# The second attention of a vision tower kernel: score products on 64 rows, subtraction on VectorE, division per query

### What does this kernel compute?

```python
q = (h @ wq.T).reshape(Bx, Tx, NH, HD).transpose(0, 2, 1, 3)
k = (h @ wk.T).reshape(Bx, Tx, NKV, HD).transpose(0, 2, 1, 3)
v = (h @ wv.T).reshape(Bx, Tx, NKV, HD).transpose(0, 2, 1, 3)
...
k = jnp.repeat(k, NREP, axis=1)
v = jnp.repeat(v, NREP, axis=1)
scores = jnp.einsum('bhtd,bhsd->bhts', q, k) / jnp.sqrt(jnp.float32(HD))
scores = jnp.where(causal[None, None], scores, jnp.float32(-1e+30))
att = jax.nn.softmax(scores, axis=-1)
y = jnp.einsum('bhts,bhsd->bhtd', att, v).transpose(0, 2, 1, 3).reshape(Bx, Tx, Cx)
x = x + y @ wo.T
```

### What does the change do?

The score products of a pair's two images use only the 64 rows of their image, so four masked copies of the keys are made and not eight. VectorE subtracts the maximum while it moves the scores to SBUF, and ScalarE exponentiates a whole tile in one instruction, without a bias or a sum. The values get a 17th column of ones for each head, so that the value product, now with the weights stationary and queries as output rows, gives the sums too; VectorE divides its result, which TensorE turns back before the projection, now one product. The order on each engine is by pair-steps `k`. On all engines the loop over rounds is unrolled, and the last round prepares no next one. Cut to its core:

```diff
+        c[16 * h:16 * h + 16, C_HK + h % NH] = HD ** -0.5
+        c[16 * h:16 * h + 16, C_ONE + h] = 1.0
...
-        wtok = both("wtok", [TC, NT, 72])
+        wtok = both("wtok", [TC, NT, 40])
+        va = both("va", [128, 2 * PAIRS, 2 * NH, HV])
+        tails = both("tails", [128, 2 * QA])
+        rc = both("rc", [128, 4 * NH])
...
-            with sp.Fori(1, ROUNDS) as r:
+            for r in range(1, ROUNDS):
...
                 def values_out(st):
                     act.wait_ge(s_v2.sem, s_v2.at(r, 1, st))
-                    A(vt[st][:, 0:PAIRS, :].rearrange("q i e -> q (i e)"), PS[:, 4 * st, :], ACT.Copy)
-                    A(vt[st][0:QB, PAIRS:, :].rearrange("q i e -> q (i e)"), PS[0:QB, 4 * st + 1, :],
-                      ACT.Copy).then_inc(s_v2e.sem, 1)
-
-                def mask_k(hf, st):
+                    A(va[st][:, 0:PAIRS, :, 0:HD].rearrange("q i h e -> q (i h) e"),
+                      PS[:, 4 * st, :].rearrange("q (n e) -> q n e", e=HD), ACT.Copy)
+                    A(va[st][0:QB, PAIRS:, :, 0:HD].rearrange("q i h e -> q (i h) e"),
+                      PS[0:QB, 4 * st + 1, :].rearrange("q (n e) -> q n e", e=HD), ACT.Copy).then_inc(s_v2e.sem, 1)
+
+                def mask_k(st):
 
                     act.wait_ge(s_rq[1].sem, s_rq[1].at(r, 2, st))
-                    h = NH * hf
-                    A(first(km[st][:, h]), first(k2[st][:, :]), ACT.Copy, scale=cst[:, C_HM + h:C_HM + h + 1]).then_inc(s_km.sem, 1)
+                    A(first(km[st][:, 0]), first(k2[st][:, :]), ACT.Copy, scale=cst[:, C_HK:C_HK + 1]).then_inc(s_km.sem, 1)
 
                 values_out(0)
-                mask_k(0, 0)
+                mask_k(0)
                 values_out(1)
-                mask_k(0, 1)
-                mask_k(1, 0)
-                mask_k(1, 1)
-
-                def attn2_exp(w):
-
-                    st, u = w % 2, w // 2
-                    b, p, e = PS[:, 4 * st + u % 2], pw[st][u % 2], ex[st][:, u % 2]
-                    act.wait_ge(s_m2.sem, s_m2.at(r, w + 1))
-                    if w >= 4:
-                        act.wait_ge(s_t2.sem, s_t2.at(r, w - 3))
-                        act.wait_ge(s_i2.sem, s_i2.at(r, w - 3))
-                    if u % KINDS < 2:
-                        for h in range(NH):
-                            t = slice(h * QA, (h + 1) * QA)
-                            last = A(p[:, t], b[:, t], ACT.Exp, bias=e[:, 0, h:h + 1], accum_out=e[:, 1, h:h + 1])
+                mask_k(1)
+
+                def attn2_exp(k, kind):
+
+                    st = k % 2
+                    if kind < 2:
+                        act.wait_ge(s_sub.sem, s_sub.at(r, 2 * k + kind + 1))
+                        A(pw[st][kind], pw[st][kind], ACT.Exp).then_inc(s_ex.sem, 1)
                     else:
-                        last = A(p[:, 0:S], b[:, 0:S], ACT.Exp, bias=e[:, 0, 0:1], accum_out=e[:, 1, 0:1])
-                    last.then_inc(s_e2.sem, 1)
-
-                def attn2_out(w):
-
-                    st, u = w % 2, w // 2
-                    act.wait_ge(s_t2.sem, s_t2.at(r, w + 1))
-                    if w >= 2:
-                        act.wait_ge(s_o2.sem, s_o2.at(r, w - 1))
-                    b = PS[:, 4 * st + 2]
-                    if u % KINDS < 2:
-                        A(pt[st][:, :], b, ACT.Copy).then_inc(s_pt2.sem, 1)
+                        act.wait_ge(s_mx.sem, s_mx.at(r, KINDS * k + 3))
+                        A(pw[st][0][:, 0:S], PS[:, 4 * st, 0:S], ACT.Exp, bias=mx[st][:, 8:9]).then_inc(s_ex.sem, 1)
+
+                def attn2_out(k, kind):
+
+                    st = k % 2
+                    act.wait_ge(s_tr2.sem, s_tr2.at(r, KINDS * k + kind + 1))
+                    if kind < 2:
+                        A(pt[st][:, :], PS[:, 4 * st + 2, :], ACT.Copy).then_inc(s_pt2.sem, 1)
                     else:
-                        A(pt[st][:, 0:QA], b[:, 0:QA], ACT.Copy)
-                        A(pt[st][0:QB, QA:2 * QA], b[0:QB, QA:2 * QA], ACT.Copy).then_inc(s_pt2.sem, 1)
-
-                for w in range(2 * U2):
-                    attn2_exp(w)
-                    if w >= 2:
-                        attn2_out(w - 2)
-                attn2_out(2 * U2 - 2)
-                attn2_out(2 * U2 - 1)
+                        A(tails[st][:, :], PS[:, 4 * st + 2, 0:2 * QA], ACT.Copy).then_inc(s_pt2.sem, 1)
+
+                for k in range(2 * PAIRS + 1):
+                    if k:
+                        attn2_out(k - 1, 1)
+                        attn2_out(k - 1, 2)
+                    if k < 2 * PAIRS:
+                        attn2_exp(k, 0)
+                        attn2_out(k, 0)
+                        attn2_exp(k, 1)
+                        attn2_exp(k, 2)
...
-                for hf in range(2):
-                    for st in range(2):
-                        dve.wait_ge(s_rq[1].sem, s_rq[1].at(r, 2, st))
-                        for h in range(NH * hf + 1, NH * hf + NH):
-                            V.tensor_scalar(first(km[st][:, h]), first(k2[st][:, :]), cst[:, C_HM + h:C_HM + h + 1], None,
-                                            ALU.mult).then_inc(s_kd.sem, 1)
-
-                def attn2_max(w):
-
-                    st, u = w % 2, w // 2
-                    b, e = PS[:, 4 * st + u % 2], ex[st][:, u % 2]
-                    dve.wait_ge(s_s2.sem, s_s2.at(r, w + 1))
-                    if w >= 4:
-                        dve.wait_ge(s_e2.sem, s_e2.at(r, w - 3))
-                    if u % KINDS < 2:
-                        V.tensor_reduce(e[:, 0, :], b.rearrange("q (h t) -> q h t", h=NH), AX.X, ALU.max, negate=True).then_inc(s_m2.sem, 1)
+                for st in range(2):
+                    dve.wait_ge(s_rq[1].sem, s_rq[1].at(r, 2, st))
+                    for h in range(1, NH):
+                        V.tensor_scalar(first(km[st][:, h]), first(k2[st][:, :]), cst[:, C_HK + h:C_HK + h + 1], None,
+                                        ALU.mult).then_inc(s_kd.sem, 1)
+
+                def heads(ap):
+                    return ap.rearrange("q (h t) -> q h t", h=NH)
+
+                def attn2_max(k, kind):
+
+                    st = k % 2
+                    if kind < 2:
+                        dve.wait_ge(s_pr.sem, s_pr.at(r, 2 * k + kind + 1))
+                        V.tensor_reduce(mx[st][:, NH * kind:NH * (kind + 1)], heads(PS[:, 4 * st + kind, :]), AX.X, ALU.max,
+                                        negate=True).then_inc(s_mx.sem, 1)
                     else:
-                        V.tensor_reduce(e[:, 0, 0:1], b[:, 0:S], AX.X, ALU.max, negate=True).then_inc(s_m2.sem, 1)
-
-                def attn2_weights(w):
-
-                    st, u = w % 2, w // 2
-                    p, e = pw[st][u % 2], ex[st][:, u % 2]
-                    n = NH if u % KINDS < 2 else 1
-                    dve.wait_ge(s_e2.sem, s_e2.at(r, w + 1))
-                    V.reciprocal(e[:, 2, 0:n], e[:, 1, 0:n]).then_inc(s_i2.sem, 1)
-                    dve.wait_ge(s_i2.sem, s_i2.at(r, w + 1))
-                    if n > 1:
-                        v = p.rearrange("q (h t) -> q h t", h=NH)
-                        V.tensor_tensor(v, v, e[:, 2, :].unsqueeze(2).broadcast_to([128, NH, QA]), ALU.mult).then_inc(s_n2.sem, 1)
-                    else:
-                        V.tensor_scalar(p[:, 0:S], p[:, 0:S], e[:, 2, 0:1], None, ALU.mult).then_inc(s_n2.sem, 1)
-
-                def attn2_values(w):
-
-                    st, i = w % 2, w // 2 // KINDS
-                    n = 2 * i + st
-                    dve.wait_ge(s_o2.sem, s_o2.at(r, w + 1))
-                    if i >= 1:
-                        dve.wait_ge(s_at.sem, s_at.at(r, n - 1))
-                    V.tensor_copy(on[st], PS[:, 4 * st + 3, 0:2 * S]).then_inc(s_on.sem, 1)
-
-                def residual(w):
-                    st, i = w % 2, w // 2 // KINDS
-                    dve.wait_ge(s_at.sem, s_at.at(r, 2 * i + st + 1))
+                        dve.wait_ge(s_tl.sem, s_tl.at(r, k + 1))
+                        V.tensor_reduce(mx[st][:, 8:9], PS[:, 4 * st, 0:S], AX.X, ALU.max, negate=True).then_inc(s_mx.sem, 1)
+
+                def attn2_less(k, kind):
+
+                    st = k % 2
+                    dve.wait_ge(s_mx.sem, s_mx.at(r, KINDS * k + kind + 1))
+                    V.tensor_tensor(heads(pw[st][kind]), heads(PS[:, 4 * st + kind, :]),
+                                    mx[st][:, NH * kind:NH * (kind + 1)].unsqueeze(2).broadcast_to([128, NH, QA]),
+                                    ALU.add).then_inc(s_sub.sem, 1)
+
+                def attn2_norm(k):
+
+                    st = k % 2
+                    o = PS[:, 4 * st + 3, 0:4 * NH * HV].rearrange("q (h e) -> q h e", e=HV)
+                    dve.wait_ge(s_vo.sem, s_vo.at(r, KINDS * k + 3))
+                    V.reciprocal(rc[st][:, :], o[:, :, HD]).then_inc(s_nr.sem, 1)
+                    dve.wait_ge(s_nr.sem, s_nr.at(r, KINDS * k + 1))
```

(254 more changed lines are left out.)

4 lines of the change are left out of this document (removed).

### Where does the old version spend its time?

How to read it: one execution, slowest core, us unless ns; L and a number is a source line. 1 busy time by engine, 2 the same in 40 slices (tenths; PEclk the granted TensorE clock), 3 DMA queues, 4 the chain that set the end, 5 groups by cost and what they waited for, 6 DMA issues and landing times.

```text
span 1051.1 us, 19779 instructions
## 1 busy us (share of the span) xinstructions
PE 914.6 (87%) x5998; PEld 644.3 (61%) x5998; DVE 755.2 (72%) x1672; ACT 530.5 (50%) x1686; POOL 226.3 (22%) x255
## 2 busy tenths in 40 slices
PE   3958998999795899899989589989998858998997
PEld 3635456877663555687765354667776535557775
DVE  7776755889468665599936866569993678547997
ACT  5723765544271466554437058655444615656443
POOL 8044001222005300122200630012220143002221
PEclk9978998999896989899979699989998969987999
DMA  5000000000100000000010000000001000000000
GB/s 173 1 1 1 1 1 1 2 1 13 38 2 0 1 1 2 1 1 2 13 38 2 0 1 1 2 1 1 13 1 38 1 1 1 2 1 1 2 12 13
DMA packets 12025, 10.12 MB, mean 10 GB/s; under 512 B 10048, under 2 KB 10304, under 8 KB 11904
## 3 DMA queue, kind: packets, MB, share of 16 engines
q1 hardware_dynamic: 11904, 8.67, 3.0%
HBM read 6.31 MB, written 2.36 MB: 8 GB/s over the span
## 4 chain that ended last, share of the span: by engine, by line
PE 72%; DVE 17%; issue 5%; ACT 5%; POOL 1%; DVEq 0%; DMA 0%
PE PS L1381 9%; PE PS L1368 5%; PE PS L1372 5%; PE PS L1373 4%; PE PS L1369 4%; PE PS L1242 4%; DVE km L856 4%; PE PS L1275 3%; PE PS L1257 3%; PE PS L1288 3%; DVE km L887 3%; PE PS L1135 2%; PE PS L1179 2%; PE PS L1100 2%; PE PS L1278 2%
## 5 line engine op out<-in xcount | busy, mean ns | idle before, releaser
L700 ACT ACTIVATE sg<-PS 128x384 f32<-128x384 f32 x264 | 129.2, 491 | 162.0 <-PE PS L1369 154.7
L1039 DVE TENSOR_TENSOR tg<-sg,PS 128x384 f32<-128x384 f32 x264 | 143.2, 547 | 13.7 <-ACT sg L700 10.3
L490 POOL TENSOR_TENSOR km<-tg,km 128x384 f32<-128x384 f32 x88 | 90.4, 1027 | 286.6 <-DVE tg L1039 233.3
L1048 DVE TENSOR_TENSOR km<-tg,km 128x384 f32<-128x384 f32 x176 | 116.1, 660 | 9.3 <-ACT km L694 3.4
L1381 PE MATMUL PS<-km,w2t 128*64 128x192 f32 x1056 | 105.3, 335 | 2.0 <-DVE km L1048 2.0
L1368 PE MATMUL PS<-xs,w1h 128*128 128x384 f32 x264 | 101.8, 386 | 0.0
L641 ACT ACTIVATE t<-PS,ex 128x128 f32<-128x128 f32 x256 | 89.5, 361 | 23.4 <-DVE ex L898 23.4
L1372 PE MATMUL PS<-xs,w3h 128*128 128x384 f32 x264 | 96.3, 365 | 1.4 <-DVE tg L1039 1.4
L1373 PE MATMUL PS<-xs,w3l 128*128 128x384 f32 x264 | 90.6, 343 | 0.0
L1369 PE MATMUL PS<-xs,w1l 128*128 128x384 f32 x264 | 90.5, 343 | 0.0
L1381 PEld LDWEIGHTS PS<-km,w2t 128*64 128x64 f32 x1056 | 68.0, 136 | 30.9 <-issue 19.9
(11 more groups left out here) (199 smaller groups left out, 2015.8 us busy)
## 6 DMA issues: line engine op xcount, KB each, us to landing
img<-in_x_dram SPq DMA_DIRECT2D x20, 144.0 KB, 3.2
out_dram<-ot SPq DMA_DIRECT2D x16, 144.0 KB, 2.5
km<-in_up_dram SPq DMA_DIRECT2D x2, 704.0 KB, 8.2
wt<-in_small_dram SPq DMA_DIRECT2D x1, 704.0 KB, 6.8
cst<-in_consts_dram SPq DMA_DIRECT2D x1, 544.0 KB, 5.3
w2t<-in_down_dram SPq DMA_DIRECT2D x1, 352.0 KB, 9.3
km<-in_small_dram SPq DMA_DIRECT2D x1, 192.0 KB, 5.2
km<-in_experts_dram SPq DMA_DIRECT2D x1, 64.0 KB, 6.5
```

What stands on the lines that cost most here:

```text
L490: nc.gpsimd.tensor_tensor(hh[:, n % HH], tg[:, n % 3], wbs[:, c % 2], ALU.mult).then_inc(s_hp.sem, 1)
L700: A(sg[:, n % 2], PS[:, n % 2, 0:CW], ACT.Silu).then_inc(s_sg.sem, 1)
L1039: V.tensor_tensor(tg[:, n % 3], sg[:, n % 2], PS[:, 2 + n % 2, 0:CW], ALU.mult).then_inc(s_tg.sem, 1)
L1048: V.tensor_tensor(hh[:, n % HH], tg[:, n % 3], wbs[:, c % 2], ALU.mult).then_inc(s_hd.sem, 1)
```

### How fast was the old version?

| | before |
|---|---|
| median of the timed runs | 1054.13 us |
| the profiled execution | 1052.88 us |
| its span | 1051.1 us |
| PE busy | 914.6 us (87%) |
| DVE busy | 755.2 us (72%) |
| ACT busy | 530.5 us (50%) |
| POOL busy | 226.3 us (22%) |
| mean granted TensorE clock | 0.902 |

### What did the forecast say?

The prediction took TensorE to bound the second attention and summed 1054 + 32 (attention) - 13 (boundaries) - 8 (waits on constants) = 1065 us. As half-row overlap may be fuller, it chose 1061 us, range 1033 to 1086.

### Faster or slower?

Change in run time: +1.4%.

The changed kernel takes 1068.6 us (median of four, 1064.7 to 1075.2) against 1054.5 us (median of four), a ratio of 1.014 with a 95% interval of 1.0086 to 1.0195: slower by about 14 us. The profiled execution has a span of 1067.8 us, against 1051.1 before.

The account below looks back on a forecast made before the run.

Parts of the forecast that it names:

- TensorE bounds the second attention, and its work per step hardly changes: Second attention, once in each of four rounds: TensorE hardly waits between pair-steps; work stays near 7.0 us a step.
- New waits for VectorE's division lengthen each step to 8.1 us: Second attention: TensorE idles 0.7 us before turning results and 0.4 before the projection, so 8.1 us a step.
- Plus 8 us a round, 32 in all: Second attention: longer steps, with filling and draining alike and masking halved, add 8 us per round, 32 in all.
- Straight rounds give 13 us at the boundaries and 8 elsewhere: Round boundaries: unrolling removes 4.36 us of issue three times, minus 13; waits on constants may save some 8 more.
- The 8 us guessed for waits on constants: Unrolled rounds: waits on constants instead of register values may save some 8 us, a guess from small issue gaps.
- The halved masking saves 1.4 us a round: Masking of the keys in the second attention: it halves, from 2.85 us to 1.4.
- A lighter ScalarE buys nothing: Second attention: ScalarE gets much lighter, which gains no time, as it isn't on the path.

Follow-up runs that it names:

- the one with the short maximum: The changed kernel, but VectorE takes the second image's maximum over the first 8 of 128 keys of each head: 1074.57 us, ratio 1.0164.

### Why the forecast of 1061 us was nearly right, and by which steps it wasn't

The forecast was 1061 us, slower, with a range of 1033 to 1086; measured were 1068.6 us, 14 us (1.4%) slower than before. The change is two, and they pull apart: with the rounds unrolled alone the kernel took 1024.0 us, 3.1% less than the kernel before beside it, and the new attention costs about 4.6% on top of that. By these ratios both terms were forecast too small, the gain at 21 us where it is 33 and the loss at 32 where it is 48, and the loss has in part another cause than the one forecast. That the sum came within 8 us is in good part luck.

**The main cause of the slowdown is TensorE's clock.** The new attention's value products stream 17 columns each behind a load of 128 columns of weights, and TensorE was granted 0.81 to 0.89 in the second attention, where before it had 0.91 to 0.95. With nothing changed but those products, made to stream 136 columns each (all into the same place, which leaves out the heads' separate results), the granted clock was 0.98 to 1.00 and the kernel took 1038.3 us, 3% less than the changed kernel, although it did more work. The new attention's stretches are 31 us longer than the old ones in the profile, and 26 of these went away with it (300.9 to 275.1 us; the old attention takes 270.1). Outside them it took 6 us less too (766.9 to 761.1 us); most of this lies in the stage ahead of the fourth attention, 86.7 against 79.9 us at granted clocks of 0.80 and 0.87, and whether the value products have a part in that is not shown.

**The second cause is waiting, and less work paid for it.** TensorE is idle 43 us in the four new attentions, against 19 before. With wide value products the 43 stay, but its busy time there is 232 us, against 251 before, so that at a clock of 0.98 to 1.00 the new attention is only 5 us longer than the old one was at 0.91 to 0.95. No run took this new idle time away as a whole; swapping two pairs of calls in TensorE's order brought it from 43 to 37 us.

Step by step:

- *TensorE bounds the second attention, and its work per step hardly changes.* Right. A step at full clock went from 7.0 us to 7.41, of which about 0.66 us is idle, so the work fell a little. The value products were forecast at 2.3 us for sixteen passes and took 1.86 in the chain at full clock (0.80 and 1.06 us for eight each); the two half-row score products were forecast to overlap to 1.3 us and took 1.06 us.
- *New waits for VectorE's division lengthen each step to 8.1 us.* The waits came, smaller than forecast, and the number was met by the clock: the steps of round two average 8.07 us, but as steps of 7.41 us at full clock and of about 9 us at the lower clock. The forecast saw 1.1 us of idle time a step; it is 0.66, 0.48 of it before the turning back. Swapping TensorE's order, so that it works while VectorE divides, shortened a step by 0.17 us. With 0.5 us of a maximum taken from VectorE in the midst of that chain a step at full clock still took 7.41 us, as the turning back on TensorE, 0.45 us, took its place.
- *Plus 8 us a round, 32 in all.* The profile has plus 6.2 to 6.5 us in three rounds and 11.8 in the first, 30.8 in all. What was not in the forecast is the clock; it also makes the difference between the first round (0.81) and the others (0.88 and 0.89), as the idle time is the same in all.
- *Straight rounds give 13 us at the boundaries and 8 elsewhere.* Right in its direction. The kernel with only this took 33 us less by its ratio of 0.969, and 19 us less in the profiled execution, which was 10 us above its median. The term mis-sized was the boundary: beside the stops (4.36, 3.73 and 3.76 us in issue, where three of 4.36 were forecast) it has a lower clock behind each, at which the next 112 products took 11.5 us at the first boundary; with the loops unrolled they took 7.1. The stages behind the stops took 8.8 us less in all. The 8 us guessed for waits on constants don't show in the profile: apart from the stops and those stages, it lost 2.6 us.
- *The halved masking saves 1.4 us a round.* VectorE's masking went from 6.96 us for twelve to 4.59 for six, 2.4 less. TensorE's idle time at the start of the attention hardly shows it: in the first 12 us of round two's it is 4.4 us before and 4.0 after. Each instruction is dearer, 748 ns in the median against 474, with the longest at 1.27 us in either kernel; I take the long ones to be those that run beside GpSimd's 2.4 us of multiplication, which both kernels have, but no run tried it.
- *A lighter ScalarE buys nothing.* It has 65 us less to do, and the chain of a step at full clock has none of its instructions in it. No run tried it alone.

In the Trainium skill, TensorE: Matmul & The Clock Gate, a section on a second failure mode of the clock tells of a kernel in which short idle times between groups of matmuls made the clock go back and forth. Here the trace agrees that the clock goes back and forth without any long stop of TensorE, but the short stops alone are not enough for it: the kernel with wide value products has the same 10.9 us of them in each attention and kept a clock of 0.98 to 1.00.

The same page of the Trainium skill, under LDWEIGHTS, says that a weight load takes about its columns divided by 1.2 in ns, however many rows it has; for 128 columns that makes an estimate of 107 ns. Here the spacing agrees, and the length of one doesn't: eight loads of 128 columns took 192 ns each, overlapped, and spanned 0.97 us, which puts their starts 111 ns apart; for the length, what was measured holds here. The rows agree: two loads of 128 rows took 0.30 us and two of 16 rows 0.29.

Open is why the first round is granted less than the others in the same attention (0.81 against 0.88), and why one execution of nearly the same program (the one with the short maximum) had 0.71 in its second round. The runs show that widening the value products brings the clock up here, but not by what rule. Another arrangement that streams more columns and gives the right result wasn't tried.

### What carries over to other kernels?

Ask of a rebuilt TensorE stage not only how long its instructions take, but how much each streams: products of 17 columns behind 128 columns of weights kept the engine busy here and were granted a slower clock, and other work on TensorE beside them slowed too (a set of score products from 1.06 to 2.01 us). Compare the granted clock of the same stretch before and after, before you go after waits; steps of unequal length with the same work are its mark. And judge two independent changes apart: here a gain of 3.1% hid most of a loss of 4.6%.

### What did the runs show of the hardware that was not expected?

- More work ran faster: value products of 136 columns in place of 17 took 0.13 us more for eight passes, raised the granted clock of the stretch from 0.81 to 0.89 up to 0.98 to 1.00, and the kernel went from 1.014 to 0.984 of the time before.
- A stop of 4.4 us at a loop's end cost more than itself: the 96 small products behind it took 5.36 us in place of 3.00, and the next 16 took 6.12 in place of 4.08. The clock can be low there without the stop as well: at the third boundary of the changed kernel, which has none, they took 5.20 and 5.02 us, and 5.22 and 5.00 at the second of the kernel with wide value products.
- Two products of 64 rows each and 512 columns, on different halves of the rows, four passes in all, took 1.06 us in the chain; the same two with 128 rows took 1.72.
- Where the granted clock varied between executions of one program, its time did too: with TensorE's order swapped, four executions lay between 1059.3 and 1090.5 us at mean clocks of 0.895 down to 0.860, where the wide value products kept within 1035.6 to 1043.0.
